# Relu of k and of q as one 512-column ScalarE operation in an adaLN block with attention and routed experts

**Trace summary.** How to read it: one execution, slowest core, us unless ns; L and a number is a source line. 1 busy time by engine, 2 the same in 40 slices (tenths; PEclk the granted TensorE clock), 3 DMA queues, 4 the chain that set the end, 5 groups by cost and what they waited for, 6 DMA issues and landing times.

```text
span 204.7 us, 6233 instructions
## 1 busy us (share of the span) xinstructions
PE 174.6 (85%) x1313; PEld 148.7 (73%) x1314; DVE 146.3 (72%) x813; ACT 141.3 (69%) x461; POOL 109.6 (54%) x172
## 2 busy tenths in 40 slices
PE   0878888899999999999676889999999999999800
PEld 0644556677777777777566679799999999999700
DVE  1785799989999999899977889665646546556310
ACT  2235756899999999998687846566676766767400
POOL 8212383337665666665874667654635445445430
PEclk9999999999999999999978999999999999999975
DMA  5618487305555455522783233277666454200000
GB/s 161 192 42 225 148 290 141 88 2 182 183 180 179 142 180 180 181 81 95 245 263 100 77 116 111 74 188 196 187 173 170 140 144 115 68 25 30 15 0 0
DMA packets 22297, 27.17 MB, mean 133 GB/s; under 512 B 2727, under 2 KB 18737, under 8 KB 22272
## 3 DMA queue, kind: packets, MB, share of 16 engines
q1 hardware_dynamic: 18240, 16.75, 30.1%
q0 software_dynamic: 3744, 10.01, 13.7%
q10 hardware_dynamic: 288, 0.13, 0.2%
HBM read 16.85 MB, written 10.48 MB: 134 GB/s over the span
## 4 chain that ended last, share of the span: by engine, by line
PE 41%; DVE 21%; ACT 17%; issue 9%; DMA 4%; POOL 2%; DVEq 1%; SPq 1%; ACTq 0%; POOLq 0%
PE ps L1073 14%; PE ps L1085 13%; ACT xn L583 3%; PE ps L1125 3%; ACT hT L600 2%; ACT h2T L627 2%; DMA wmod_sb<-in_L_wmod_dram 2%; ACT xn L605 2%; PE ps L1059 2%; DVE err L740 2%; ACT k_sb L589 1%; PE ps L1116 1%; ACT v_sb L590 1%; DVE gated L901 1%; PE ps L1102 1%
## 5 line engine op out<-in xcount | busy, mean ns | idle before, releaser
L565 ACT ACTIVATE actT<-ps,b1T 128x128 f32<-128x128 f32 x156 | 44.7, 367 | 26.3 <-PE ps L1073 25.4
L478 POOL DMA_INDIRECT out_dram<-res,dst_no x39 | 38.7, 991 | 33.7 <-DVE res L979 23.3
L1073 PE MATMUL ps<-tT,w_tile 128*128 128x128 f32 x312 | 43.3, 281 | 0.3 <-DVE w_tile L966 0.3
L1085 PE MATMUL ps<-w_sb,actT 128*128 x312 | 41.9, 277 | 1.1 <-DVE scaled L976 0.7
L523 POOL DMA_INDIRECT row_table<-rows,row_no x32 | 32.3, 1009 | 19.7 <-POOL rows L513 9.0
L1085 PEld LDWEIGHTS ps<-w_sb,actT 128*128 128x128 f32 x312 | 37.9, 192 | 2.5 <-issue 2.4
L1073 PEld LDWEIGHTS ps<-tT,w_tile 128*128 128x128 f32 x312 | 39.3, 196 | 0.5 <-issue 0.4
L966 DVE COPY w_tile<-w_sb 128x512 f32 x36 | 15.5, 431 | 19.3 <-PE ps L1073 12.3
L488 POOL TENSOR_TENSOR gain<-silu_u,inv 128x256 f32<-128x256 f32 x16 | 10.0, 626 | 23.4 <-DVE inv L752 23.4
L583 ACT ACTIVATE xn<-x_sb,shift,inv 128x128 f32<-128x128 f32 (+1 forms) x32 | 14.0, 488 | 2.9 <-DVE shift L889 2.7
L1125 PE MATMUL ps<-wkvuT,hT 128*128 128x384 f32 x32 | 14.2, 528 | 1.5 <-ACT hT L600 1.3
(11 more groups left out here) (184 smaller groups left out, 419.4 us busy)
## 6 DMA issues: line engine op xcount, KB each, us to landing
got<-row_table SPq DMA_DIRECT2D x39, 193.0 KB, 2.7
w_sb<-in_L_ffn_w_dram SPq DMA_DIRECT2D x16, 256.0 KB
row_table<-got POOLq DMA_DIRECT2D x4, 386.0 KB, 3.7
gateB<-mod_rows SPq DMA_DIRECT2D x4, 256.0 KB, 5.2
x_sb<-in_L_attn_x_dram SPq DMA_DIRECT2D x1, 1024.0 KB, 8.4
gate2B<-mod_rows SPq DMA_DIRECT2D x4, 256.0 KB, 5.1
out_dram<-res,dst_no POOLq DMA_INDIRECT x39
x_sb<-in_L_attn_x_dram SPq DMA_DIRECT2D x1, 512.0 KB, 4.8
```

Source lines behind the costliest of these rows:

```text
L478: nc.gpsimd.indirect_dma_start(out=out_rows, out_offset=bass.IndirectOffsetOnAxis(ap=dst_no[:, s:s + 1], axis=0), in_=res[:, s, :], in_off ...
L565: last = nc.scalar.activation(actT[:, s, ch * P:(ch + 1) * P], hid_ps[:, k % PAIR, ch * P:(ch + 1) * P], ACT.Gelu, bias=b1T[:, bass.ds(e * ...
L1073: last = nc.tensor.matmul(hid_ps[:, k % PAIR, ch * P:(ch + 1) * P], w1_tile[:, s, ch * P:(ch + 1) * P], tT[:, s, :], start=True, stop=True)
L1085: nc.tensor.matmul(y, actT[:, s, ch * P:(ch + 1) * P], w2_sb[:, bass.ds(e * FF + ch * D, D)], start=(ch == 0), stop=False)
```

**Timings so far.**

- median of three runs: 206.17 us (205.18 to 206.32)
- profiled execution: its time, its span: 206.41 us, 204.7 us
- granted TensorE clock, mean: 0.974 of full speed
- busy TensorE (matmuls): 174.6 us, 85%
- busy VectorE: 146.3 us, 72%
- busy ScalarE: 141.3 us, 69%, 461 instructions
- busy GpSimd: 109.6 us, 54%
- chain that ended last: PE 41%, DVE 21%, ACT 17%, issue 9%

**Computes.**

```python
h = _layernorm(x, axis=-1) * (1 + ca) + sa
# attention: 16 heads of 8
q = jax.nn.relu(proj(Wq)) / scale
k = jax.nn.relu(proj(Wk)) / scale
v = proj(Wv)
u = jax.nn.silu(proj(Wu))
kv = jnp.einsum('bhlk,bhlv->bhkv', k, v)
out = jnp.einsum('bhlk,bhkv->bhlv', q, kv)
out = _srms_norm(out) * u
...
x = x + ga * _L0_attn_ref(h, ...)
h = _layernorm(x, axis=-1) * (1 + cb) + sb
x = x + gb * _L0_ffn_ref(h, gate_w, w1, b1, w2, b2)
```

**Modification.** The Relu of k and the Relu of q, two ScalarE operations of 256 columns in each turn with v's copy between them, become one of 512 columns. It reads the first and the last 128 columns of both PSUM banks and writes a buffer that k and q share. Its place is k's, ahead of v's copy. One semaphore stands for both; the matmuls read the shared buffer.

```diff
-        qT = sb("qT", [P, PAIR, SEQ])
-        k_sb = sb("k_sb", [P, PAIR, T, D])
+        kq_sb = sb("kq_sb", [P, PAIR, T, 2, D])
...
         kvu_ps = ps[:, 1:3, 0:3 * D]
         qT_ps = ps[:, 1:3, 3 * D:4 * D]
+        kq_ps = ps[:, 1:3, :].rearrange("p n (j d) -> p n j d", j=4)[:, :, 0::3, :]
...
                     sc.wait_ge(kvu_ready, b + 1)
-                    nc.scalar.activation(k_sb[:, s % PAIR, :, :], kvu_ps[:, :, 0:D], ACT.Relu).then_inc(k_done, 1)
+                    nc.scalar.activation(kq_sb[:, s % PAIR, :, :, :], kq_ps, ACT.Relu).then_inc(kq_done, 1)
                     nc.scalar.activation(v_sb[:, s % PAIR, :, :], kvu_ps[:, :, D:2 * D], ACT.Copy).then_inc(v_done, 1)
-                    nc.scalar.activation(qT[:, s % PAIR, :].rearrange("p (n k) -> p n k", n=T), qT_ps, ACT.Relu).then_inc(qT_done, 1)
                     nc.scalar.activation(tanh_u[:, s % PAIR, :, :], kvu_ps[:, :, 2 * D:3 * D], ACT.Tanh, scale=0.5).then_inc(tanh_done, 1)
...
-                        last = nc.tensor.matmul(kv_ps, k_sb[:, s % PAIR, n, :], v_sb[:, s % PAIR, n, :], start=(n == 0), stop=(n == T - 1))
+                        last = nc.tensor.matmul(kv_ps, kq_sb[:, s % PAIR, n, 0, :], v_sb[:, s % PAIR, n, :], start=(n == 0), stop=(n == T - 1))
...
-                        pe.wait_ge(qT_done, b)
+                        pe.wait_ge(kq_done, b)
...
-                    pe.wait_ge(qT_done, b + 1)
+                    pe.wait_ge(kq_done, b + 1)
...
-                        last = nc.tensor.matmul(att_ps[:, n * D:(n + 1) * D], qT[:, s % PAIR, n * P:(n + 1) * P], kv_sb[:, s % PAIR, :], start=True, stop=True)
+                        last = nc.tensor.matmul(att_ps[:, n * D:(n + 1) * D], kq_sb[:, s % PAIR, n, 1, :], kv_sb[:, s % PAIR, :], start=True, stop=True)
```

More of the change, by code:

```diff
@@ L296, in adaln_block @@
         xn_done, xnT_ready, hT_done = sem("xn_done"), sem("xnT_ready"), sem("hT_done")
-        kvu_ready, qT_done = sem("kvu_ready"), sem("qT_done")
-        k_done, v_done, tanh_done, silu_done = sem("k_done"), sem("v_done"), sem("tanh_done"), sem("silu_done")
+        kvu_ready, kq_done = sem("kvu_ready"), sem("kq_done")
+        v_done, tanh_done, silu_done = sem("v_done"), sem("tanh_done"), sem("silu_done")
         kv_ready, kv_done, att_ready, sq_done = sem("kv_ready"), sem("kv_done"), sem("att_ready"), sem("sq_done")
```

**After the run.** The kernel now needs 1.5% more time.

| | before | changed |
|---|---|---|
| median, first measurement | 205.94 us (205.18 to 206.32, 4 runs) | 209.16 us (207.70 to 209.74, 4 runs) |
| ratio, first measurement | | 1.015, 95% interval 1.0089 to 1.0211 |
| median, second measurement | 206.50 us (205.14 to 207.91, 23 runs) | 208.44 us (207.09 to 209.41, 12 runs) |
| ratio, second measurement | | 1.0086, 95% interval 1.0053 to 1.012 |
| profiled execution: time, span | 206.41 us, 204.7 us | 207.70 us, 205.8 us |

The kernel is slower by about one per cent.

The account below looks back on a forecast made before the run. ScalarE was taken to set the pace, TensorE close behind in a loop through v_sb. Eight turns losing 0.27 us each, about 2 us, less 0.2 absorbed, gave +1.8 us: 207.9 us, range 206.2 to 209.5.

Parts of the forecast that it names:

- The fusion saves almost nothing: On ScalarE, 256 columns cost 0.26 us of the engine, so 512 fused columns cost about 0.53 us: no gain.
- No slack for a late v: From v_sb over TensorE's kv and att matmuls to sq, only 0.04 us of slack for v_sb starting 0.27 us later.
- ScalarE sets the pace: In the stretch the change touches, ScalarE paces the turns at 5.20 us, with TensorE close behind and dependent in a loop.
- The loss per turn: In the turns, v_sb to v_sb takes 5.47 us against 5.20, or 0.27 us more.
- The number of turns: Eight turns from 41 to 84 us, most paced by ScalarE; no loss behind 84 us, where VectorE paces.
- The sum: Over the whole kernel, about 2 us from eight turns, less 0.2 us absorbed by turns that already wait: +1.8 us.
- A fast two-bank operation: Other side: fused operation at 0.40 us gains ScalarE 0.13 us a turn; 205.4 us if TensorE catches up.

**Why the prediction was right in its direction, and where its steps missed.**

**The main cause.** In the kernel before, ScalarE copied v between the Relu of k and the Relu of q. With both Relus fused ahead of it the copy of v starts 0.22 us later in each turn of the software pipeline, TensorE's kv matmuls (k with v) wait for it, and the turns grow from 5.20 to 5.38 us late in the pipeline and by 1.48 us over the ten turns from 42 to 96 us (52.49 to 53.97). Moving the Relu of q ahead of v without fusing anything lengthened the turns to 5.45 us and the kernel to 1.011 times its time; keeping the fused operation but not letting the kv matmuls wait for v brought the turns to 5.15 us and the kernel to 0.9978. So the order costs; the fusion by itself costs nothing.

**The fusion saves almost nothing: right, a little mis-sized.** The forecast took 512 columns at twice the price of 256, 0.53 us, because neighbouring operations start 0.26 us apart although each is listed with 0.36 to 0.39. Measured by starts, it is 0.48 us: 0.05 saved in a turn. With the two matmuls that add x left out of both kernels, so that another copy of ScalarE releases TensorE, the turns differ by the same 0.05 us: 5.30 us with separate operations, 5.25 with the fused one. The Trainium skill ("ScalarE: Activation LUTs", What ACT_TABLE_LOAD costs) gives an operation with immediate scale and bias 186 ns and 0.833 ns for a column, 93 ns of which overlap with the next. By it the starts would be 306 and 519 ns apart, an estimate; the slope agrees with the trace (0.22 us for 256 further columns is 0.86 ns each), while the fixed part that a fusion removes measured about 0.05 us, not 0.09.

**No slack for a late v: right, but the wait lies elsewhere.** The forecast read the slack at the square of the attention output, where the matmuls that make this output (att) end 0.04 us ahead of it. The idle time appeared one operation earlier, at h2T, which scales the second layer norm's transposed output: eight waits, 2.4 us, from 44 to 84 us. Only in the two turns behind 84 us is it at the square, as forecast (the att matmuls' listed end at 88.95, the square's start at 88.99). The old trace had the wait at h2T, hidden, as its two timelines show:

```profile
76.51 0.38 PE L1130 MATMUL ps<-ident_gate,xn 128*128 128x128 f32 x2
...
76.63 0.41 ACT L623 ACTIVATE x_sb<-ps 128x256 f32<-128x256 f32 x1
77.08 0.56 ACT L627 ACTIVATE h2T<-ps,modT 128x256 f32<-128x256 f32 x1
```

There h2T starts 0.19 us after the listed end of the transposes that release it (76.51 + 0.38 = 76.89 to 77.08), and it has the same distance in the changed kernel, where the wait is listed (55.82 to 56.01); the matmuls' ends are modelled in the profile, so it is the equality that counts. No idle time was listed here before, as ScalarE's preceding operation ran until 77.04. So the forecast's "ScalarE sets the pace" was half of it: the pace was already that of a loop from v over TensorE to h2T and back. The old chain of waits itself ran on TensorE alone from 58.29 to 66.30 us.

**The loss per turn: too large.** Forecast 0.27 us, measured 0.18 in a late turn. The delay of v's start is 0.22 and not 0.27, since the fused operation is 0.05 cheaper; the other 0.04 is the part from h2T to the Relu, 1.81 us in place of 1.85. Only the last three of the eight turns had it, 0.54 us together. The first five, from 42 to 69 us, also grew by 0.54 us together, 0.11 each: the kernel before took 5.21 to 5.29 us for four of them and 5.71 for the fifth, which became shorter (5.60).

**The number of turns: too small.** The forecast counted eight turns and took no loss behind 84 us, because the chain of waits ran over VectorE there. The two turns behind it grew by 0.20 us each (5.18 and 5.04 to 5.38 and 5.24), and the chain now stays on v, TensorE's matmuls and ScalarE until 95 us. The chain had named one engine where two were nearly level; the one that it did not name took over when v came late.

**The sum.** Eight turns of 0.27 are 2.16 us; the forecast rounded them to 2, took off 0.2 for turns that wait anyway, and added 1.8 to 206.17, which is 208.0 and not 207.9. The trace has 1.08 us in those eight turns (42.27 to 43.35) and 0.40 in the two behind, so the number came near by two errors that partly cancel, which is luck. The measured loss is 1.8 us by the ratio 1.0086 (interval 1.1 to 2.5 us) and 3.1 us by the first, smaller set of runs, with medians of 208.44 and 209.16 us, both inside the forecast's range of 206.2 to 209.5. The 0.3 us between the turns' loss and the 1.8 is within the interval, and no cause for it was sought. A fast two-bank operation at 0.40 us, which the forecast named as the way to a faster kernel, did not occur: it took 0.48. (Eight turns of its 0.13 us would give 205.1 us, not the forecast's 205.4.)

**What to carry to other kernels.**

Fusing two operations moves every operation that stood between them: work out the new end of each result that another engine waits for before counting the saved overhead, which was 0.05 us here against a delay of 0.22. Put the operations that release the other engine first. Here v's copy and the fused Relu both gate the kv matmuls; with v's copy ahead of the fused Relu these would be free after some 0.26 + 0.58 = 0.84 us, an estimate from the starts and durations above, against 0.87 as changed and 0.63 with two narrow operations, so by this estimate the other order would hardly help. It was not run. Judge slack by the distance from the releaser's end to the waiting instruction's start, not by listed idle time, and treat a chain's engine as the pace setter only if the next one has room for the delay. Removing work helps only where the engine does not wait behind it anyway: leaving out the two matmuls that add x, 0.43 us of TensorE in each turn, did not shorten the turns (5.20 to 5.30 us), as they had run while TensorE waited for a copy of ScalarE.

**What the hardware showed that was not expected.**

TensorE's clock fell for a stretch near the end of the turns in some executions and not in others, and this hides losses of this size in a single trace. In a table of stretches (us, busy time of each engine, granted clock, DMA share, GB/s) the kernel before reads:

```profile
96.00:106.00 10.00, 7.26 (x49) 5.29 (x49) 9.60 (x65) 8.03 (x23) 8.13 (x14) 0.96 0.80 241
106.00:115.00 9.00, 6.57 (x50) 5.78 (x48) 6.44 (x48) 7.40 (x24) 4.30 (x10) 0.86 0.40 130
```

With the Relu of q moved ahead of v's copy and nothing fused:

```profile
96.00:106.00 10.00, 7.50 (x55) 5.73 (x53) 9.73 (x65) 8.32 (x23) 7.59 (x13) 1.00 0.70 208
106.00:115.00 9.00, 6.49 (x55) 5.23 (x53) 7.10 (x53) 8.15 (x26) 5.37 (x10) 1.00 0.55 167
```

In the fused kernel with the two matmuls that add x left out:

```profile
96.00:106.00 10.00, 6.73 (x40) 5.01 (x40) 9.52 (x65) 7.46 (x21) 7.46 (x13) 0.73 0.83 234
106.00:115.00 9.00, 7.56 (x51) 6.83 (x52) 6.24 (x43) 7.28 (x24) 4.85 (x9) 0.73 0.45 139
```

The granted clock is either 1.0 (2.4 GHz) or 0.5 (1.2 GHz), and these are means of the two. TensorE was busy for 7.26, 7.50 and 6.73 of the 10 us from 96 to 106 in the three. The Trainium skill ("TensorE: Matmul & The Clock Gate", What's actually happening) says that a clock gate sets one of two rates by how busy the array has been of late. The order of the three agrees with it; that this is the cause is not shown here.

What goes with it can be read from the seven traces, from the start of the last copy of v to the end: 108.7 us with a mean clock of 1.00 from 96 to 115 us, 109.7 to 110.1 us in the four with 0.91, the kernel before and the fused one among them, and 111.2 and 111.7 us with 0.82 and 0.73 (in the two without the matmuls that add x, so that other work differs too). So the execution profiled with the Relu of q moved and nothing fused, which lost 2.01 us in the ten turns, gained 1.4 of them back behind them, and its span of 205.2 us is only 0.5 above the one before. The start differs as well: of two executions of the fused kernel one was 1.2 us behind from 22 us on, after matmuls between 16 and 21 us had taken nearly twice as long (1.22 against 0.71 us for the same four), though the profile lists a granted clock of 1.00 for both. Which executions fall is not settled here; the turns' lengths, and medians of many runs, are the safer readings for a change of one per cent.
